# First transposes on the matmul engine, shared absolute sums, and transfers issued at other places in a feed-forward, attention, feed-forward block

**Trace summary.** One profiled execution on the slowest core, in us unless ns is written; L12 is line 12 of the kernel. 1 busy time (PEld: TensorE's weight loads), 2 busy tenths in 40 slices (PEclk: granted clock), 3 DMA queues, 4 the chain that ended last, 5 costly groups with the idle time before them and its releaser, 6 DMA issues.

```text
span 4826.5 us, 58841 instructions; the slowest of 8 cores (4794.8 to 4826.5 us)
## 1 busy us (share of the span) xinstructions
PE 4474.9 (93%) x20780; PEld 2030.4 (42%) x20780; DVE 2106.2 (44%) x2814; ACT 1320.3 (27%) x1277; POOL 784.5 (16%) x881
## 2 busy tenths in 40 slices
PE   0079999999999999999999999999999999999999
PEld 0034444444444444444444444444444444444444
DVE  1268874446667444312113100453334564545441
ACT  4476654534444110211121111110000120212110
POOL 0033320000000000255565500000000000010000
PEclk9999999999999999999999999999999999999999
DMA  9969889967666521523334311763333444888775
GB/s 306 321 237 315 283 299 328 326 229 248 228 232 221 186 82 55 197 84 130 136 135 150 138 70 31 204 201 127 120 120 120 150 164 155 249 237 250 230 215 166
DMA packets 339678, 926.68 MB, mean 192 GB/s; under 512 B 124736, under 2 KB 190400, under 8 KB 281536
## 3 DMA queue, kind: packets, MB, share of 16 engines
q1 hardware_dynamic: 202224, 553.24, 36.5%
q0 software_dynamic: 67536, 336.11, 19.3%
q10 hardware_dynamic: 69632, 33.57, 2.5%
HBM read 696.32 MB, written 201.33 MB: 186 GB/s over the span
## 4 chain that ended last, share of the span: by engine, by line
PE 85%; DMA 7%; SPq 2%; issue 2%; DVE 2%; ACT 1%; DVEq 1%; POOL 0%; ACTq 0%; POOLq 0%
PE ps L421 26%; PE ps L479 17%; PE ps L543 16%; PE ps L678 5%; PE ps L642 5%; PE ps L694 5%; PE ps L627 5%; PE ps L663 5%; DMA wp<-cfc 4%; PE ps L604 2%; SPq L1939 2%; DMA wp<-cpj 1%; DMA q2d<-qs 1%; ACT junk L726 0%; DMA ul<-u_d 0%
## 5 line engine op out<-in xcount | busy, mean ns | idle before, releaser
L421 PE MATMUL ps<-yTA,qo 128*128 128x512 f16 x4096 | 920.3, 383 | 48.4 <-ACT qo L743 26.4
L479 PE MATMUL ps<-qs,aP 128*128 128x512 fp8e4 x4096 | 887.9, 380 | 14.4 <-ACT qs L743 10.1
L543 PE MATMUL ps<-ring,ao 128*128 128x512 fp8e4 x3584 | 774.0, 379 | 1.1 <-DVE us L1190 1.1
L421 PE MATMUL ps<-tt,qo 128*128 128x512 f16 x3072 | 686.9, 380 | 8.6 <-DVE us L1175 8.6
L421 PEld LDWEIGHTS ps<-yTA,qo 128*128 128x128 fp8e4 x4096 | 403.2, 99 | 545.0 <-issue 73.8
L479 PEld LDWEIGHTS ps<-qs,aP 128*128 128x128 f16 x4096 | 401.4, 98 | 500.7 <-issue 20.6
L543 PEld LDWEIGHTS ps<-ring,ao 128*128 128x128 f16 x3584 | 350.6, 98 | 424.2 <-issue 2.1
L421 PEld LDWEIGHTS ps<-tt,qo 128*128 128x128 fp8e4 x3072 | 301.0, 98 | 374.3 <-issue 14.4
L1456 DVE SCALAR_TENSOR_TENSOR acc<-ps,vec,acc 128x512 f32<-128x512 f32 x256 | 192.1, 750 | 354.1 <-PE ps L479 336.8
L726 ACT ACTIVATE junk<-wp 128x2048 bf16<-128x2048 f32 x124 | 236.2, 1906 | 164.2 <-DMA wp<-cfc 109.1
L1206 DVE TENSOR_TENSOR mbh<-us,mbh 128x1024 f16<-128x1024 f16 x252 | 248.6, 987 | 13.4
(11 more groups left out here) (136 smaller groups left out, 3872.0 us busy)
## 6 DMA issues: line engine op xcount, KB each, us to landing
wp<-cpj SPq DMA_DIRECT2D x124, 1024.0 KB, 9.1
wp<-cfc SPq DMA_DIRECT2D x116, 1024.0 KB, 10.3
ring<-q2o SPq DMA_DIRECT2D x224, 512.0 KB, 5.4
qo<-q1d POOLq DMA_DIRECT2D x46, 1792.0 KB, 9.1
u_d<-us POOLq DMA_DIRECT2D x128, 512.0 KB, 4.0
wst<-watt SPq DMA_DIRECT2D x64, 1024.0 KB, 6.6
ul<-u_d SPq DMA_DIRECT2D x128, 256.0 KB, 3.9
ulo<-u_d ACTq DMA_DIRECT2D x256, 128.0 KB, 5.9
```

Of the source, the lines that this page charges most:

```text
L421: i = te.matmul(bank(bank_no), qo[slot][:, o:o + 128], moving(h, p, k), start=(start and k == 0), stop=(k == 7), skip_group_check=not start)
L479: i = te.matmul(bank(b), aP[kp % 2][:, jl * 1024 + tc * 128:jl * 1024 + (tc + 1) * 128], qs[slot][:, jl * 512:(jl + 1) * 512], start=(jl = ...
L543: ins = te.matmul(bank(b + g), a[:, kk * 256 + g * 128:kk * 256 + (g + 1) * 128], ring[r % 6][:, k * 512:(k + 1) * 512], start=(start and ...
```

**Timings so far.**

| what | value |
|---|---|
| timed runs, median (lowest to highest) | 5454.96 us (5134.07 to 5481.6) |
| profiled execution, time | 4828.14 us |
| its span on the slowest core | 4826.5 us |
| spans of the 8 cores | 4794.8 to 4826.5 us |
| granted TensorE clock, cores | 0.992 to 0.995 |
| TensorE busy | 4474.9 us (93%) |
| VectorE / ScalarE / GpSimd busy | 2106.2 / 1320.3 / 784.5 us |
| first matmul | at 257.8 us |

**Reference program.**

```python
def ternary_quantize(w):
    scale = jnp.maximum(jnp.mean(jnp.abs(w)), EPS)
    return scale * clip(round(w / scale), -1, 1)

def ffn(x, c_fc, c_proj):                       # c_fc, c_proj: 2048 x 8192
    h = x @ ternary_quantize(c_fc)
    h = quantized_relu2(h)                      # square of relu, 255 steps of the row's maximum
    return h @ ternary_quantize(c_proj).T

x = x + 0.5 * ffn(layernorm(x), c_fc, c_proj)   # x: 8 x 2048 x 2048
x = x + attn(layernorm(x), Wq, Wk, Wv, Wo)      # scores between features, over the sequence
x = x + 0.5 * ffn(layernorm(x), c_fc, c_proj)
```

**Change tried.** Five things are changed. (1) The first eight turned tiles are made by TensorE, as matmuls with the identity into PSUM, and copied by VectorE into `yTA`. (2) Of the last eight absolute sums before the mean, four are formed by VectorE. The signs of the first slab are formed in another order. (3) The residual blocks 2 and 3 of the second projection are issued by GpSimd after one and two slabs, not all at its beginning. (4) The first two slab loads of part C are issued within the attention part, after its eighth tile, and the first slab load of the second half of part A's second projection is issued one slab earlier. (5) The roundings of the activations in the second half of the first projection stand at other places in VectorE's program. The tiles of x beyond the eighth still come in pairs through transposed writes.

```diff
+FIRST = (2, 0, 1, 3)
@@ pe_mm1_slab
-            te.wait_ge(s_sign, 4 * s + 3)
+            te.wait_ge(s_sign, 4 * s + (3 if s else 1))
...
+    def pe_turn0(te, t):
+        te.wait_ge(s_ynorm, t + 1)
+        for b in range(4):
+            if t >= 2:
+                te.wait_ge(s_tcp, 4 * (t - 2) + b + 1)
+            for q in range(4):
+                k = 4 * b + q
+                o = ((t % 2) * 4 + b) * 512 + q * 128
+                i = te.matmul(ps[:, o:o + 128], ys[x_slot(t)][:, k * 128:(k + 1) * 128], identh[:],
+                              start=True, stop=True)
+            i.then_inc(s_tp, 1)
...
@@ pe_ffn
+            for t in range(8):
+                pe_turn0(te, t)
+            te.wait_ge(s_tcp, 32)
             pe_mean(te, 0)
@@ act_ffn
             for t in range(64):
-                act_mean(se, t, 0, t)
+                if t < 56 or t % 2 == 0:
+                    act_mean(se, t, 0, t)
...
             for u in range(4):
-                act_sign(se, 64 + u, u)
+                act_sign(se, 64 + FIRST[u], u)
...
+    def dve_turn0(ve, t):
+
+        y3 = yTA[0][:].rearrange("p (k c) -> p k c", c=1024)
+        for b in range(4):
+            ve.wait_ge(s_tp, 4 * t + b + 1)
+            ve.tensor_copy(out=y3[:, 4 * b:4 * b + 4, t * 128:(t + 1) * 128],
+                           in_=bank((t % 2) * 4 + b)[:].rearrange("p (q c) -> p q c", q=4)
+                           ).then_inc(s_tcp, 1)
+
+    def dve_abs(ve, k):
+
+        piece_wait(ve, k)
+        ve.scalar_tensor_tensor(out=junkd[:], in0=wbuf(k)[:], scalar=-1.0, in1=wbuf(k)[:],
+                                op0=OP.mult, op1=OP.max, accum_out=pmat[:, k:k + 1])
+        ve.drain()
...
@@ dve_ffn, start
                 dve_ln0_norm(ve, j)
+                dve_turn0(ve, 2 * j)
+                dve_turn0(ve, 2 * j + 1)
             for i in range(1, 5):
                 dve_turned(ve, F, 0, i)
+            for k in (57, 59, 61, 63):
+                dve_abs(ve, k)
             dve_mean(ve, 0)
...
@@ dve_ffn, second half of the first projection
+            if 6 < s <= 14:
+                dve_round_a(ve, F, v - 1)
             if 6 <= s < 14:
                 dve_z(ve, F, v)
             dve_slab_a(ve, F, 16 + s)
...
-            if 6 <= s < 14:
-                dve_round_a(ve, F, v)
-                v += 1
-                dve_z(ve, F, v)
             dve_slab_b(ve, F, 16 + s)
...
             if 6 <= s < 14:
                 dve_round_a(ve, F, v)
-                v += 1
+                dve_z(ve, F, v + 1)
+                v += 2
@@ pool_ffn
-        for dp in range(1, 4):
-            pool_xacc_block(gp, F, src, 0, dp)
+        pool_xacc_block(gp, F, src, 0, 1)
         for h in range(2):
             if F.first and h == 0:
                 for i2 in range(16):
+                    if i2 in (1, 2):
+                        gp.wait_ge(F.mm2, 8 * i2)
+                        pool_xacc_block(gp, F, src, 0, i2 + 1)
                     gp.wait_ge(s_sign, 64 + 4 * (i2 + 1))
                     gp.dma_start(out=q2d[i2], in_=qs[i2 % 2][:]).then_inc(s_qst[i2 % 2], 16)
@@ sp_ffn
-                if k >= 14 and (k - 14) % 5 == 0 and (k - 14) // 5 < 8:
-                    sp_turn0(sy, (k - 14) // 5)
...
-            sp_q(sy, F, 0)
-            sp_q(sy, F, 1)
             for r in range(224):
                 sp_part(sy, F, r)
...
-                if F.loaded(sl) and i == 0 and h == 1 and first:
-                    sp_q(sy, F, sl)
...
                 for t in range(4):
+                    if h == 0 and i == 15 and t == 1:
+                        sp_q(sy, F, sl + 1)
@@ sp_attn
         for t in range(16):
+            if t == 8:
+                sp_q(sy, Cc, 0)
+                sp_q(sy, Cc, 1)
```

More of the change, by code:

```diff
@@ L64, in piece_free @@
 def piece_free(k):
-    return 0 if 56 <= k < 60 else k - 7 if 60 <= k < 64 or 72 <= k < 76 else k - 3
+    return 0 if 56 <= k < 60 else k - 7 + (k in (72, 73)) if 60 <= k < 64 or 72 <= k < 76 else k - 3
 class Ffn:
@@ L212, in build_program @@
     junk0 = [at(f"junk0{i}", [128, 2048], BF16, O_Q + (16 + 4 * i) * KB) for i in range(2)]
+    junkd = at("junkd", [128, 2048], BF16, O_Q + 24 * KB)
     junk1 = [at(f"junk1{i}", [128, 2048], BF16, O_ACC + 4 * i * KB) for i in range(2)]
@@ L316, in build_program @@
     sc_exp = sem("sc_exp")
-    sc_rs = sem("sc_rs")
+    s_tp = sem("tp")
+    s_tcp = sem("tcp")
     m_pe = sem("m_pe")
@@ L431, in pe_mm1_slab @@
         else:
-            te.wait_ge(s_sign, 4 * s + 3)
+            te.wait_ge(s_sign, 4 * s + (3 if s else 1))
         if s == 0:
+            if F.first and h == 0:
+                te.wait_ge(F.tc, 4)
             for i in range(4):
-                te.wait_ge(F.yT[i], 32 * (h + 1))
+                if not F.first or h:
+                    te.wait_ge(F.yT[i], 32 * (1 if F.first else h + 1))
         for p in F.products(sl):
@@ L723, in act_mean @@
             se.wait_ge(s_ynorm, 16)
-        if k >= 2:
-            se.wait_ge(s_wfree, k - 1)
-        se.activation(out=(junk1 if wi else junk0)[k % 2][:], in_=wbuf(k)[:], func=AF.Abs,
+        n = k if k < 56 or wi else 28 + k // 2
+        if n >= 2:
+            se.wait_ge(s_wfree, n - 1)
+        se.activation(out=(junk1 if wi else junk0)[n % 2][:], in_=wbuf(k)[:], func=AF.Abs,
                       bias=0.0, scale=1.0,
@@ L739, in act_sign @@
         if u < 64:
-            to = qo[slot][:, PIECE[u % 4] * 2048:(PIECE[u % 4] + 1) * 2048]
+            o = PIECE[FIRST[u]] if u < 4 else PIECE[u % 4]
+            to = qo[slot][:, o * 2048:(o + 1) * 2048]
         else:
@@ L1085, in dve_ln0_norm @@
         for t in (2 * j, 2 * j + 1):
-            if t >= 4:
-                b = t - 4 if t < 10 else t - 2
-                ve.wait_ge(A.yT[b % 4], 16 * (b // 4 + 1))
+            if 4 <= t < 8:
+                ve.wait_ge(s_tp, 4 * (t - 3))
+            elif 8 <= t < 10:
+                ve.wait_ge(s_tp, 32)
+            elif t >= 10:
+                ve.wait_ge(A.yT[(t - 2) % 4], 16 * ((t - 2) // 4 - 1))
             ve.tensor_scalar(out=ys[x_slot(t)][:], in0=xs[x_slot(t)][:], scalar1=col(V_RS + t % 2),
@@ L1091, in dve_ln0_norm @@
                              op1=OP.add).then_inc(s_ynorm, 1)
-    def dve_mean(ve, wi):
-        ve.wait_ge(s_wfree, 64 if wi == 0 else 192)
-        ve.tensor_reduce(out=col(V_PART + wi), in_=pmat[:], axis=AX.X, op=OP.add).then_inc(s_part, 1)
+    def dve_turn0(ve, t):
[10 more added lines that the diff above has]
+        ve.drain()
+    def dve_mean(ve, wi):
+        ve.wait_ge(s_wfree, 60 if wi == 0 else 192)
+        i = ve.tensor_reduce(out=col(V_PART + wi), in_=pmat[:], axis=AX.X, op=OP.add)
+        i.then_inc(s_part, 1)
+        if wi == 0:
+            ve.nop().then_inc(s_wfree, 4)
     def dve_scale(ve, wi):
@@ L1138, in dve_turned @@
             for j in range(4):
-                ve.wait_ge(F.yT[j], 32 * (h + 1))
+                if not F.first or h:
+                    ve.wait_ge(F.yT[j], 32 * (1 if F.first else h + 1))
+            if F.first and not h:
+                ve.wait_ge(s_tcp, 32)
             if h:
@@ L1211, in dve_s1 @@
         q = qo[s % 2]
-        ve.wait_ge(s_sign, 4 * s + 2)
+        ve.wait_ge(s_sign, 4 * s + (2 if s else 3))
         ve.tensor_tensor(out=q[:, S1 * 2048:(S1 + 1) * 2048], in0=q[:, S3 * 2048:(S3 + 1) * 2048],
@@ L1483, in dve_ffn @@
             for u in range(4):
-                dve_round_w(ve, 64 + u, u)
+                dve_round_w(ve, 64 + FIRST[u], u)
             dve_s1(ve, 0)
@@ L1626, in recip @@
             ve.wait_ge(sc_exp, e + 1)
-            ve.reciprocal(out=col(V_RSUM + e), in_=col(V_SUM + e)).then_inc(sc_rs, 1)
+            ve.reciprocal(out=col(V_RSUM + e), in_=col(V_SUM + e))
             ve.drain()
```

**Estimate beforehand.** TensorE was taken as busy for 93% of the span, so only its waits could yield gains, with the start bound by transfers; 20 + 4 + 10 + 18 = 52 us off a 5455 us median gave about 5400 us, range 5090 to 5455.

**Effect.** Faster: a run takes 1.1% less time than it did.

The changed kernel runs at 0.9886 of the time of the kernel before, with a 95% interval of 0.9847 to 0.9924: 1.1% faster, within 2%. Its profiled execution took 4784.79 us where the one before took 4828.14 us. The median of all its six timed executions is 4995.92 us, that of six of the kernel before 4986.28 us. The ratio so rests on 4829.36, 4832.96 and 4838.5 us for the kernel before and on 4771.8 and 4784.79 us for the changed one.

The account below looks back on a forecast made before the run.

Parts of the forecast that it names:

- Turns on TensorE: Start: without eight transposed writes of about 0.5 MB each and their queue stops, the last weight piece lands 12 to 15 us earlier.
- the start's 20 us: Start, before the first matmul: gain counted from dropping the transposed writes (12 to 15 us) and sharing the last sums (up to 7).
- Shared last sums: End of the start: eight last sums of 1.9 us, shared between two engines instead of ScalarE alone, give up to 7 us more.
- First product behind one sign, not three: First projection's beginning: the first product waits for one sign instead of three, a gain of 4 us.
- Nothing given back: Start into first projection: the sum counted 20 and 4 us in full, with no deduction for later waits for signs.
- the whole 24 us of the start: Start: 20 us from transfers and sums plus 4 us for the first product, all counted in the sum.
- the way to the other side: Counter-case: time won returns as waits for signs, and VectorE's copies and sums lengthen the start; 5475 us, no separate chance given.
- a weight stream near its rate: First projection, counter-case's cause: the weight stream is itself near its rate, so time won by starting earlier returns as waits.
- Second projection: ScalarE stood 19.0 us behind a store queued after three residual blocks; one block a slab removes TensorE's 10 us wait.
- 4 us more at its middle: Second projection, between the halves: an earlier slab load removes most of a 4.1 us wait; part of 18 us together.
- Slab loads of part C: First slab of the second feed-forward part: earlier loads remove most of a 16.1 us wait; 18 us together with the 4.1.
- Moved roundings: First projection, second half: moving the roundings of activations changes no wait that ends last; no gain counted.

**Why the prediction was wrong in its time and nearly right in its share.**

**The time.** About 5400 us was forecast, with a range of 5090 to 5455 us; the median measured is 4995.92 us. The failing step is the base. A gain of 52 us was taken off a median of 5455 us, of three executions that lay at 5134, 5455 and 5482 us, though the profiled execution had taken 4828 us. Three more executions of the same kernel took 4829, 4833 and 4838 us, as the profiled one had. The range began at 5090 us and had no room for that. A better base alone would not have been enough: 4826.5 less 52 us is 4774 us, which is where the changed kernel's two shortest executions lie (4771.8 and 4784.79 us), but four of its six took 4954 to 5566 us, and the median is taken over them all.

**The share.** 52 us of 4826.5, or 1.1%, was forecast; the ratio is 0.9886 (0.9847 to 0.9924), 1.1% faster. That the sum was near is luck in part: one term came to almost nothing, and others were larger than forecast. With only the later changes in (residual blocks one a slab, slab loads issued earlier, roundings moved) the kernel runs at 0.9899 of before; with only the changes of the start, at 0.9984. So the main cause of the 1.1% is the later changes, some 49 us of the timed 4833: transfers that no longer stand behind others in a queue. The start has some 8 us, with an interval that reaches down to none.

- **Turns on TensorE, forecast as 12 to 15 of the start's 20 us.** As a local effect right, and larger than forecast: without eight transposed writes the last piece of weights lands earlier, and the mean is formed at about 233 us where it was formed at 250 to 259. With the turns put back as transposed writes it is formed at 250 to 259 us again.
- **Shared last sums, forecast at up to 7 us.** Nothing, where it was tested: with the shared sums and the old turns the mean came at the old time, as VectorE waited 3.49 us for the last piece to land. Eight sums of ScalarE in a row looked like a queue of work, but with half of them gone the engines stood and waited for the pieces. Whether they give anything beside the new turns was not tried.
- **First product behind one sign, not three, forecast at 4 us.** Right as a local effect: TensorE's first wait for signs fell from 9.8 to 5.1 us. With the old order back in the changed kernel the first product came 3.2 us later.
- **Nothing given back: the step of the sum that failed.** The prediction counted the whole 24 us of the start and named their return as waits for signs only as the way to the other side. It happened: the first product came 26.7 us earlier (mean of cores), and the stretch from there to the second projection took 833.6 us where it had taken 814.6. With the later changes alone it took 810.2 us, so the start's changes gave back 23.4 us. The cause that the prediction gave for such a return, a weight stream near its rate, is not what made most of it: of the 23.4 us, 15.7 hang on the transposed writes of the later tiles: as plain copies they bring 833.6 down to 817.9 us, while in the kernel before the same replacement does nothing (813.0 to 812.8 us on cores 0 to 3). They got slower, 12.7 us for two in SyncE's queue where it was 9.8, and the pieces of weights behind them in that queue are issued later. With the turns of the start as transfers again the first products of a pair are 7 to 9 us apart as before, two writes take 10.5 us and the stretch 813.6 us. That the overlap within a pair is the reason rests on this agreement, and on the lengths case by case in five kernels: 14.5 us for two writes where the cores of a pair issue them less than 3 us apart, 9.9 us at more than 7 us. A kernel that keeps the early start and holds the two cores apart was not tried, so this step is argued, not shown. The other 8 us of the return stay open.
- **Second projection, forecast at 10 us, with 4 us more at its middle.** The mechanism was right: three residual blocks stood ahead of a store in GpSimd's queue. The size was right in the mean, 13.7 us, and too small where it counts. The metric is the slowest core, and the gain is 18 to 21 us on the four cores that started last (908.3 to 887.7 us on core 0) and 5 to 13 us on the others.
- **Slab loads of part C, forecast at 14 us of a wait of 16.1.** Right, and a little small: the stretch from attention to the later products of part C is 18.4 us shorter.
- **Moved roundings, forecast to change nothing.** With the later changes alone the first projection is 4.4 us shorter, and the 8.6 us for which TensorE had waited on VectorE's evictions on the slowest core (4.8 us in the mean) are gone. A small gain was missed.

**What to carry to other kernels.**

Take the base of an absolute forecast from the execution whose trace you read, when the timed ones are 6 to 13% over it, and let the range hold both; forecast the change as a share. Time won ahead of a stage that waits for transfers can be lost again in it, here 23.4 of 26.6 us: ask first what the stage does if it starts earlier, and whether all cores then want the same thing at the same moment. The sure gains were the plain ones, from transfers that had stood in a queue behind something they did not need.

**What the runs showed of the hardware that was not expected.**

Eight cores that run the same program can be in step or not, and a transfer's time went with it. Two transposed writes held the queue for 9.8 us in the mean when the first products of a pair were 6 to 9 us apart, and for 12.7 us when they were within 2 us. By the distance of the writes themselves it is 14.5 us for two at less than 3 us and 9.9 us at more than 7 us, and cores of different pairs in step do not slow one another (8.96 to 9.81 us with four of them within 3.2 us). The distances take the cores' spans to begin together, which the traces do not show. The page "HBM Reference" of the Trainium skill, section Specifications (TRN2), says that the two cores of a domain share its bandwidth. The transposed writes go from SBUF to SBUF, but the weight pieces of both cores come from there; the runs agree that neighbours matter, but none shows which shared part it is. Another page of the Trainium skill, "Debugging Trainium Hangs", section 3. X-Bar Transpose ‖ Remote Writes Between Cores, says that cores 2k and 2k+1 share one SEngine, which would fit as well; no run here tells the two apart.

The mean granted clock of most cores of the changed kernel is lower, 0.975 on core 7 against 0.992 on core 6 before, and no cost of it is seen. It comes from the start (busy us of PE, PEld, DVE, ACT, POOL, then clock, DMA share, GB/s), changed kernel:

```profile
100.00:238.00 138.00, 7.67 (x66) 7.17 (x66) 49.76 (x75) 71.39 (x73) 0.00 (x0) 0.52 0.97 331
```

and the kernel before:

```profile
100.00:238.00 138.00, 0.00 (x0) 0.00 (x0) 28.63 (x44) 66.59 (x70) 0.00 (x0) 1.00 0.99 321
```

Core 7, with its few turns, is recorded at the lower of the two levels (0.52, near 1.2 GHz), where an engine that had not run at all is recorded at 1.00. Six cores of the changed kernel have 0.50 to 0.52 in this stretch, but cores 0 and 4 have 1.00, and core 0's groups of 32 turns take the same 3.57 us as core 7's. So the level recorded here says nothing of how fast the turns ran. Behind the wait of 5.08 us at the first product the first 16 matmuls of core 7 took 5.53 us (5.05 to 6.47 us over the eight cores), and the 32 behind them 7.07 us; before the change the first 16 took 6.29 us.
